# A graph network layer on one core: two sums and a product of the last part's blocks on GpSimd, the beta addition after them

**Profile.** One profiled execution on the slowest core, in us unless ns is written; L12 is line 12 of the kernel. 1 busy time (PEld: TensorE's weight loads), 2 busy tenths in 40 slices (PEclk: granted clock), 3 DMA queues, 4 the chain that ended last, 5 costly groups with the idle time before them and its releaser, 6 DMA issues. The chain is left out here.

```text
span 4056.7 us, 87619 instructions
## 1 busy us (share of the span) xinstructions
PE 3675.2 (91%) x23420; PEld 2848.1 (70%) x23420; DVE 2899.7 (71%) x7504; ACT 2102.0 (52%) x6864; POOL 2809.9 (69%) x2936
## 2 busy tenths in 40 slices
PE   4999999999999999889999999999999999999974
PEld 3878877877877887776666666666666666666654
DVE  7675575576566567367888888888888888888866
ACT  5454354354345345265555555555555555555532
POOL 6777777777777777617777777777777777777702
PEclk9999999999999999999999999999999999999987
DMA  7555555555455555474555555555555455555423
GB/s 224 156 166 151 147 166 150 146 165 155 143 164 157 148 153 162 129 267 130 133 133 132 133 133 134 133 132 133 133 133 132 132 133 132 134 134 132 129 80 115
DMA packets 491309, 587.92 MB, mean 145 GB/s; under 512 B 247997, under 2 KB 345905, under 8 KB 490306
## 3 DMA queue, kind: packets, MB, share of 16 engines
q0 software_dynamic: 139312, 378.46, 34.5%
q1 hardware_dynamic: 314714, 146.43, 12.8%
q10 hardware_dynamic: 37020, 59.89, 4.1%
HBM read 492.38 MB, written 92.12 MB: 144 GB/s over the span
## 5 line engine op out<-in xcount | busy, mean ns | idle before, releaser
L1136 POOL DMA_INDIRECT work<-up_tab,work x1616 | 1540.0, 953 | 496.3 <-issue 454.6
L1419 ACT ACTIVATE work<-work 128x64 f32<-128x64 f32 x4848 | 1201.3, 334 | 835.7 <-DMA work<-up_tab,work 835.7
L598 POOL DMA_INDIRECT acc<-h_tab,rec_sb x1264 | 1196.8, 947 | 476.4 <-issue 414.0
L1447 PE MATMUL ps<-mlp,work 128*128 128x128 f32 x3232 | 763.5, 318 | 147.0 <-DVE work L1492 137.5
L1447 PEld LDWEIGHTS ps<-mlp,work 128*128 128x128 f32 x3232 | 494.4, 192 | 472.4 <-issue 297.4
L1434 PE MATMUL ps<-m_diag,work 128*128 128x512 f32 x1616 | 809.8, 625 | 9.4 <-DMA work<-r_tab 9.4
L783 PEld LDWEIGHTS ps<-work,acc 128*128 128x128 f32 x5056 | 634.2, 192 | 152.2 <-issue 128.0
L783 PE MATMUL ps<-work,acc 128*128 128x128 f32 x5056 | 650.6, 276 | 13.6 <-DVE work L909 13.6
L1450 PE MATMUL ps<-mlp,work 128*128 128x32 f32 x3232 | 630.3, 277 | 0.0
L1449 PE MATMUL ps<-mlp,work 128*128 128x32 f32 x3232 | 498.2, 236 | 0.0
L1450 PEld LDWEIGHTS ps<-mlp,work 128*128 128x128 f32 x3232 | 494.0, 193 | 0.0
(11 more groups left out here) (235 smaller groups left out, 4272.5 us busy)
## 6 DMA issues: line engine op xcount, KB each, us to landing
r_tab<-acc ACTq DMA_DIRECT2D x202, 256.0 KB
work<-r_tab SPq DMA_DIRECT2D x202, 256.0 KB
work<-up_tab,work POOLq DMA_INDIRECT x1616
acc<-h_tab,rec_sb POOLq DMA_INDIRECT x1264
mlp<-in_edge_attr SPq DMA_DIRECT2D x199, 64.0 KB
h_tab<-work SPq DMA_DIRECT2D x10, 640.0 KB, 7.6
work<-x_tab SPq DMA_DIRECT2D x1, 6400.0 KB, 21.2
x_tab<-mlp ACTq DMA_DIRECT2D x48, 128.0 KB
```

The costliest lines, as they stand in the source:

```text
L598: pool.indirect_dma_start(out=rows_1[:, s, q, :], out_offset=None, in_=h_tab, in_offset=bass.IndirectOffsetOnAxis(ap=rec_i[:, i, q:q + 1], ...
L1136: pool.indirect_dma_start(out=rows_g[:, s, q, :], out_offset=None, in_=table, in_offset=bass.IndirectOffsetOnAxis(ap=idx[:, s, q:q + 1], a ...
L1419: last = nc.scalar.activation(x1s[:, j, v, g, :], rows_g[:, s, q, (v + 1) * C:(v + 2) * C], ACT.Copy, scale=sh[:, s, a:a + 1])
L1447: nc.tensor.matmul(bank[:, 0:4 * W], pair[:, 2, :], hot[:, 1:5, :].rearrange("p a w -> p (a w)"), start=(g == 0), stop=False)
```

**Starting point.**

| | us |
|---|---|
| median of 3 executions (lowest, highest) | 4063.45 (4056.61, 4063.86) |
| profiled execution, its own time | 4058.82 |
| its span in the trace | 4056.7 |
| busy over the span: PE, DVE, ACT, POOL | 3675.2, 2899.7, 2102.0, 2809.9 |
| block phase, 3870.6 to 3945.4 | 74.8 |
| node tiles, 3945.5 to 3997 | 52 |
| normalisation and stores, 3997 to the end | 60 |

**Computes.**

```python
A0 = msg0 @ W_lin0
A1 = jnp.einsum('ncx,cd->ndx', msg1, W_lin1)
vv = jnp.sum(A1 * A1, -1)
B0 = Wc0[:, 0] * A0 + Wc0[:, 1] * A0 * A0 + Wc0[:, 2] * vv + Wc0[:, 3] * A0 ** 3 + Wc0[:, 4] * A0 * vv
B1 = (Wc1[:, 0] + Wc1[:, 1] * A0 + Wc1[:, 2] * A0 * A0 + Wc1[:, 3] * vv)[..., None] * A1
o0 = B0 @ WB0 + sc0
o1 = jnp.einsum('ncx,cd->ndx', B1, WB1) + sc1
...
n0 = xc * jax.lax.rsqrt(var + eps) * gamma0 + beta0
...
return x + concatenate([n0, n1])
```

**Modification.** GpSimd (`pool`) runs a loop over the blocks with three operations: the gate product `hp * a0` and the two additions that make `vv`. VectorE no longer has these three; it waits for `vv` on a new semaphore and has six operations a block in place of nine, and the counts of `u_el` follow from that on all engines. The beta addition stays in GpSimd's program, now behind this loop.

```diff
@@ sync @@
-                    sp.wait_ge(u_el[s], 9 * NB // 2)
+                    sp.wait_ge(u_el[s], 6 * NB // 2)
...
@@ gpsimd @@
             @block.gpsimd
             def _(pool):
+                with pool.Fori(0, NB // 2) as k:
+                    for s in range(2):
+                        vv = sq[s][:, 0, :]
+                        pool.wait_ge(u_in[s], k * 5 + 3)
+                        nc.gpsimd.tensor_tensor(hp[s], hp[s], a0[s], ALU.mult).then_inc(u_sum[s], 1)
+                        pool.wait_ge(u_in[s], k * 5 + 4)
+                        nc.gpsimd.tensor_tensor(vv, vv, sq[s][:, 1, :], ALU.add).then_inc(u_sum[s], 1)
+                        pool.wait_ge(u_sum[s], k * 3 + 2)
+                        nc.gpsimd.tensor_tensor(vv, vv, sq[s][:, 2, :], ALU.add).then_inc(u_sum[s], 1)
                 pool.wait_ge(u_x2, 16)
                 nc.gpsimd.tensor_tensor(X2[:, :, 0:C], X2[:, :, 0:C], bc(gb_sb[:, 1, :], 1, T), ALU.add).then_inc(u_beta, 1)
                 pool.wait_ge(u_scl1, 1)
...
@@ vector @@
                         def after(m):
-                            dve.wait_ge(u_el[s], k * 9 + m)
+                            dve.wait_ge(u_el[s], k * 6 + m)
 
                         vv, gq = sq[s][:, 0, :], sq[s][:, 1, :]
                         dve.wait_ge(u_in[s], k * 5 + 2)
                         nc.vector.tensor_tensor(hu[s], hu[s], a0[s], ALU.mult).then_inc(u_el[s], 1)
-                        dve.wait_ge(u_in[s], k * 5 + 3)
-                        nc.vector.tensor_tensor(hp[s], hp[s], a0[s], ALU.mult).then_inc(u_el[s], 1)
                         after(1)
 
                         nc.vector.scalar_tensor_tensor(out=hu[s], in0=hu[s], scalar=wc_sb[:, 0:1], in1=a0[s],
                                                        op0=ALU.add, op1=ALU.mult).then_inc(u_el[s], 1)
-                        dve.wait_ge(u_in[s], k * 5 + 4)
-                        nc.vector.tensor_tensor(vv, vv, sq[s][:, 1, :], ALU.add).then_inc(u_el[s], 1)
-                        after(4)
-                        nc.vector.tensor_tensor(vv, vv, sq[s][:, 2, :], ALU.add).then_inc(u_el[s], 1)
+                        dve.wait_ge(u_sum[s], k * 3 + 3)
                         dve.wait_ge(u_in[s], k * 5 + 5)
-                        after(5)
                         nc.vector.tensor_tensor(hw[s], hw[s], vv, ALU.mult).then_inc(u_el[s], 1)
 
                         nc.vector.scalar_tensor_tensor(out=gq, in0=vv, scalar=wc_sb[:, 8:9], in1=hp[s],
                                                        op0=ALU.mult, op1=ALU.add).then_inc(u_el[s], 1)
-                        after(6)
+                        after(3)
                         nc.vector.tensor_tensor(acc[:, 0, L], hu[s], hw[s], ALU.add).then_inc(u_el[s], 1)
-                        after(7)
+                        after(4)
                         nc.vector.scalar_tensor_tensor(out=acc[:, 1:4, L], in0=bc(gq, 1, 3), scalar=wc_sb[:, 5:6],
                                                        in1=ps[:, b + 1:b + 4, 0:BN], op0=ALU.add, op1=ALU.mult).then_inc(u_el[s], 1)
                 for s in range(2):
-                    dve.wait_ge(u_el[s], 9 * NB // 2)
+                    dve.wait_ge(u_el[s], 6 * NB // 2)
```

More of the change, by code:

```diff
@@ L1567, in build @@
         u_el = [sem(f"u_el{s}") for s in range(2)]
+        u_sum = [sem(f"u_sum{s}") for s in range(2)]
         u_h2 = [sem(f"u_h2{m}") for m in range(4)]
@@ L1662, in _ @@
                         n = (k * 2 + s) * BN
-                        pe.wait_ge(u_el[s], k * 9)
+                        pe.wait_ge(u_el[s], k * 6)
                         for q, parts in enumerate((((0, 0),), ((0, 1),), ((1, 1), (2, 2)), ((2, 1),))):
@@ L1671, in _ @@
                 for s in range(2):
-                    pe.wait_ge(u_el[s], 9 * NB // 2)
+                    pe.wait_ge(u_el[s], 6 * NB // 2)
                 def pair(i, k, s):
@@ L1704, in _ @@
                         act.wait_ge(u_lin[s], k + 1)
-                        act.wait_ge(u_el[s], k * 9)
+                        act.wait_ge(u_el[s], k * 6)
                         b = 4 * s
@@ L1718, in _ @@
                 for s in range(2):
-                    act.wait_ge(u_el[s], 9 * NB // 2)
+                    act.wait_ge(u_el[s], 6 * NB // 2)
                 def pair(i, k, s):
```

**After the run.** About level: a run takes 0.14% more time than it did.

The changed kernel took 4065.27 us (median of 22 executions, 4061.64 to 4070.91), the kernel before 4059.12 us in the same number of executions (4054.52 to 4067.98). The ratio is 1.0014, with a 95% interval of 1.0008 to 1.002: slower by about 6 us, 6.2 by the medians.

A forecast was written before the change was run, and what follows sets the result against it. A loop in which TensorE and VectorE hold each other, 11.8 us per pair, was taken to bound the blocks. Five pairs +5.5 and beta -1.2 gave about +4 on 4063.45, 4067 us; range 4057 to 4078.

The forecast's parts named there:

- a pair is bound by the loop of matmuls, lines and products: In the 320-column blocks, TensorE and VectorE hold each other: 11.8 us per pair, where TensorE alone would need 11.3.
- The lengthening of a pair: In each of five block pairs, sums waiting for Pool add 0.8 to 1.5 us, say 1.1; +5.5 in all.
- An operation of 320 columns on Pool: Each Pool operation in a block: estimated at 0.85 us from additions of 3200 elements (6.93) and 960 (2.20).
- The gate product, counted as the first of three Pool operations in a row: First block: Pool's product can start at 3880.3, as ScalarE turns to squares; three operations end near 3882.9 or later.
- The beta addition at its old place: In the kernel before: stalls VectorE about 6.5 us, then a cold block of 7.24 instead of 5.66; 8.1 in all.
- The beta addition at its new place: Straight after Pool's last sum: holds up VectorE's four remaining operations by about 6.9 us; net -1.2 for the move.
- The strongest case for a slower end: All blocks: Pool and VectorE exclude each other in every operation, 1.5 us per block, +15, 4077 us; slower overall 0.20.

**Why the prediction was right.**

The forecast was a growth of about 4 us, to 4067, and no change beyond 0.2%; measured was a growth of 6.2 us by the medians, to 4065.27 (a ratio of 1.0014). The main cause: the sum of squares, which the rest of each block waits for, is made on Pool (GpSimd) in 2.20 us, counted from the end of the squares to VectorE's use of the sum, where VectorE needed 1.08. The loop of TensorE, ScalarE and VectorE thus takes 12.93 us for each pair of blocks in place of 11.81, five times, 5.6 us. The beta addition, moved behind these sums in Pool's program, gave back only 1.4 us, because it stands in VectorE's way there too. With the beta addition held until all blocks are stored, in the kernel before and in the changed one, the three operations on Pool cost 5.5 us by the medians (4059.37 against 4053.86).

- That a pair is bound by the loop of matmuls, lines and products, and not by VectorE's busy time: right. Thirty operations less on VectorE shortened nothing, because the sum came later. TensorE alone was put at 11.3 us for a pair; its forty matmuls take 11.03.
- The lengthening of a pair, forecast as 0.8 to 1.5 us and likeliest 1.1: 1.12. The three Pool operations in a row that the forecast added up give 0.84 only (the sum used at 3883.1 in place of 3882.26), and the rest up to 1.1 was put on without a reason. What filled it: with only the two additions on Pool a pair lengthened by 0.91 us, all of it two operations of 0.86 us in place of 0.49 and the handovers. The other 0.21 is exclusion: the first addition takes 1.07 us, because VectorE's second operation, itself held up by Pool's gate product, runs first.
- An operation of 320 columns on Pool, estimated at 0.85 us from two longer ones: 0.86 undisturbed. The Trainium skill, "GPSIMD Engine Reference", section "Elementwise — side-by-side cycle accounting", has such an addition take 1.96 times as long as VectorE's at 2048 elements; here it is 0.86 against 0.49, 1.76 times.
- The gate product, counted as the first of three Pool operations in a row: right in order, but its own length was hidden, since it ends with the squares. What it costs it costs through VectorE's second operation (1.24 us in place of 0.55): 0.21 us a pair here, and 0.30 with the gate product alone on Pool.
- The beta addition at its old place, in the third block, where it was forecast to cost 8.1 us (6.5 of stall and 1.6 of slower matmuls behind it): with it alone held behind the last stored block, the block phase fell from 74.8 to 66.8 us, TensorE's wait of 7.24 us became one of 0.78, and all matmuls behind the first pair took 11.03 us a pair.
- The beta addition at its new place, behind Pool's last sum, where it was forecast to hold VectorE up by 6.9 us: VectorE's product of the last block lasted 7.19 us beside Pool's 6.91, and the last block became 6.7 us longer. "Behind the blocks" in Pool's program is in front of VectorE's last four operations. So moving it saved 1.4 us, not 8. The Trainium skill, "SBUF — State Buffer", section "Who interferes with whom", says that a VectorE instruction with two inputs in SBUF contends with a GpSimd instruction that reads SBUF, and that this contention is an exclusive lock; the 7.19 us agree.
- Not foreseen: stretches at the lower clock within the blocks. The changed kernel's profiled execution had one, 1.7 us. Its first pair of blocks, which in both kernels begins at a granted clock of 0.50, was 0.6 us quicker. The terms give 5.6 - 1.4 + 1.7 - 0.6 = 5.3 us, the growth of the block phase (74.8 to 80.1).

The terms that the forecast named came to 4.2 us where it had 4.3, and each of them is borne out by a run, though the lengthening of a pair was worked out to 0.84 us only. That 4067 came within 2 us of 4065.27 is luck: it stood on a time before of 4063.45, the median of three executions, and in 22 the kernel before took 4059.12, 4.3 us less, while the growth was 2.2 us more than forecast.

The strongest case for a slower end was that Pool and VectorE exclude each other in every operation and that every block pays. The exclusion came, but a pair pays once: the second buffer's last product ends 5.3 us after the first's, as before the change (5.4), and of what the operations lose to each other 0.21 us a pair lies in the loop.

**What to carry to other kernels.**

Where two buffers take turns in a loop, what counts is the time from the last input to the result that the next step waits for. In such a loop work moved to a slower engine can gain only if its result has slack there. Here the sums had none (2.20 us in place of 1.08, and a pair of blocks became 1.12 us longer), and the gate product, which had some, took VectorE's time by exclusion instead: alone on Pool it made a pair 0.30 us longer. A long operation on Pool belongs behind a wait for the last VectorE operation that it would shut out, here behind the last stored block, where the addition of beta cost nothing that shows (4053.86 us against 4061.34 with it in the third block): being later in its own engine's program doesn't put it later than another engine's.

**What the runs showed that was not expected.**

TensorE's clock fell in the middle of the block phase without a long wait. With all three operations on Pool TensorE idled 1.9 us between pairs, and in 3 of the 8 pairs that began after such a wait (1 of 4 in the changed kernel, 2 of 4 in it with the beta addition held until all blocks are stored) the granted clock then fell, to a mean of 0.63 over the 4.6 us behind the wait in all three, and the pair's matmuls took 12.72 us in place of 11.03. In the twelve pairs of the kernels with waits of 0.8 us (only the beta addition held), 1.1 us (of the three operations only the gate product on Pool) and 1.6 to 1.7 us (only the two additions on Pool) none did. In the kernel before, behind its first pair, the clock fell once, while TensorE idled for 7.24 us behind the old beta addition, and the next block's 20 matmuls took 7.24 us in place of 5.66. That the waits of 1.9 us bring the fall about is argued from these few profiles, one execution of each kernel, and was not tested by itself.
